# The convolution kernel's prologue in overlapping quarters, spectra formed from PSUM, x loaded ahead of the zero fill, and new step lists

## What was changed

The lists of all engines are new (below their starts and the ends that are spoken of). Angles and exponents get buffers of their own, the single counter of ScalarE's functions becomes two (sines, decays), each quarter of the taps goes to DRAM by itself, the tables of the transform are made early, the spectra take the second transform straight from PSUM, and x and the first feed-forward's weights are loaded ahead of the zero fill.

```diff
 PE_ORDER = """
-xT:0 qkv:0.0 qkv:0.1 vectors fold1 xT:1 fold2b fold2a fold3 fold4:0 fold4:1 fold4:2 qT:0.0 qT:0.1 qT:0.2 qT:0.3 qT:0.4
-qT:0.5 qkv:1.0 sc:0.0.0 qkv:1.1 sc:0.0.1 sc:0.0.2 xT:2 sc:0.0.3 sc:0.0.4 sc:0.0.5 pack sc:0.1.0 sc:0.1.1 sc:0.1.2
...
-bt:32 sd:3.4 bu:31 bt:33 bd:30 bu:32 bt:34 bd:31 bu:33 bd:32 bt:35 bu:34 bd:33 bt:36 bu:35 bd:34 bt:37 bu:36 bd:35
-bu:37 bt:38 bd:36 bt:39 bu:38 bd:37 bu:39 bt:40 bd:38 bu:40 bt:41 bd:39 su:3.5 bt:42 bd:40 bu:41 bt:43 bu:42 bu:43
-sd:3.5 bt:44 bd:41 bd:42 bt:45 bd:43 bu:44 bu:45 su:3.6 su:3.7 bd:44 bd:45 sd:3.6 sd:3.7
+xT:0 qkv:0.0 qkv:0.1 vectors fold1 xT:1 fold2b fold2a fold4:0 fold3 fold4:1 qT:0.0 qT:0.1 qT:0.2 qT:0.3 qT:0.4 qkv:1.0
+qkv:1.1 sc:0.0.0 sc:0.0.1 sc:0.0.2 xT:2 qT:0.5 pack sc:0.0.3 sc:0.0.4 sc:0.0.5 sc:0.1.0 sc:0.1.1 fold4:2 sc:0.1.2
...
+bt:40 bd:38 bu:40 bt:41 bd:39 bu:41 bt:42 bd:40 su:3.3 bu:42 bt:43 bd:41 bt:44 bu:43 sd:3.3 bu:44 bt:45 bd:42 bu:45
+bd:43 bd:44 bd:45 su:3.4 su:3.5 su:3.6 sd:3.4 sd:3.5 su:3.7 sd:3.6 sd:3.7
 """
 DVE_ORDER = """
-rms:0 vectors rroot:0 fold1 vv:0 bias fold2 parts:0 fold3 steps copies:0 fold4:0 fold4:1 fold4:2 states states2
-states3 pack rms:1 fold4:3 rroot:1 args:0.0 args:0.1 args:0.2 oT:0 y:0 parts:1 copies:1 oT:1 powers:0 y:1 evac:0.0
...
-xnorm:1 oT:8 tap y:8 parts:3 spectra copies:3 spectra2 oT:9 film:0.0 film:0.1 film:0.2 film:0.3 mod:0 y:9 oT:10
+rms:0 vectors rroot:0 fold1 bias ctabs fold2 parts:0 fold3 steps copies:0 fold4:0 fold4:1 states vv:0 states2 states3
+rms:1 pack rroot:1 args:0.0 fold4:2 args:0.1 fold4:3 args:0.2 oT:0 y:0 powers:0 parts:1 args:1.0 copies:1 args:1.1
...
+xnorm:0 tap scores:0 parts:2 xn:0 copies:2 oT:5 soften:0 spectra oT:6 y:5 y:6 film:0.0 film:0.1 film:0.2 film:0.3
 """
 POOL_ORDER = """
-begin rope:0 mask:0 angles:0 mask:1 rope:1 exps:0 mask:2 mask:3 products:0 mask:4 angles:1 mask:5 mask:6 exps:1 mask:7
...
+begin rope:0 angles:0 mask:0 exps:0 mask:1 rope:1 angles:1 products:0 mask:2 exps:1 mask:3 mask:4 angles:2 products:1
+exps:2 mask:5 angles:3 mask:6 products:2 mask:7 exps:3 products:3 mask:8 mask:9 root:0.0 mask:10 rope:2 mask:11
...
 """
@@ -333,7 +333,10 @@
             uf = tb("uf", [P, JM, IM])
             ug = tb("ug", [P, JM, IM])
             ue = tb("ue", [P, JM, IM])
-            kld = pv[:, 0:NT * D // JM, :].rearrange("p a c -> p (a c)").rearrange("p (j d) -> p j d", j=NT)
+            pe_arg = tb("pe_arg", [P, JM, JM])
+            ue_arg = tb("ue_arg", [P, JM, IM])
+            kld_rows = tb("kld_rows", [P, NT, D])
+            kld = kld_rows[:, :, :]
             ctxs = tb("ctxs", [P, DV])
             ctxT = tb("ctxT", [DV, B * G])
             ctx_rep = tb("ctx_rep", [DV, B, XH * G])
@@ -344,7 +347,7 @@
             wvT = tb("wvT", [P, DV])
             w_film = tb("w_film", [P, 4 * D])
             kbd = tb("kbd", [P, B * XH * G])
-            kij = tb("kij", [IM, JM, D])
+            kij = tb("kij", [IM, 2, JM, JM])
             wvf = tb("wvf", [DV, 4 * D])
             waves = tb("waves", [P, 2, SEQ])
             zero_rows = tb("zero_rows", [P, ZERO_ROWS * D])
@@ -401,10 +404,10 @@
         consts_ready = sem("consts_ready")
         pro_sb = sem("pro_sb")
         pro_arg = sem("pro_arg")
-        pro_fun = sem("pro_fun")
+        pro_fun, sines_ready, decays_ready = (sem(n) for n in ("pro_fun", "sines_ready", "decays_ready"))
         exponents_ready = sem("exponents_ready")
         packed, angles_ready, mixed = sem("packed"), sem("angles_ready"), sem("mixed")
-        kij_sent = sem("kij_sent")
+        kij_sent = [sem(f"kij_sent{n}") for n in range(2)]
         kld_landed = sem("kld_landed")
         kconst_ready = sem("kconst_ready")
         taps_ready = sem("taps_ready")
@@ -506,7 +509,11 @@
             load(index[:, :], t["c_index"].partition_broadcast(P), ld_s4)
             load(offs[:, :], t["c_offs"], ld_s4)
             load(dskip[:, :], t["L0_xattn_D_skip"].rearrange("(c p) -> c p", p=P), ld_s4)
-            load_x(1)
+            for b in range(1, B):
+                load_x(b)
+            load(wt[:, 0:HID], t["L0_xattn_W1"], ld_wt)
+            load(wt[:, HID:2 * HID].rearrange("p (c d) -> p c d", c=HC),
+                 t["L0_xattn_W2"].rearrange("(c p) d -> p c d", p=P), ld_wt)
             load(waves[:, 0, :], t["c_cos"][0:P, :], ld_dft)
             load(waves[:, 1, :], t["c_sin_fwd"][0:P, :], ld_dft)
             for k, name in ((NSTREAM + 1, "c_sin_inv"), (NSTREAM + 2, "c_cos")):
@@ -522,14 +529,11 @@
                 load(rows_dram[at:at + n, :].rearrange("(p n r) w -> p n (r w)", p=P, r=ZERO_ROWS),
                      zero_rows[:, :].unsqueeze(1).broadcast_to([P, n // (P * ZERO_ROWS), ZERO_ROWS * D]), blanked)
                 load(rows_dram[at + n:at + GROUP_ROWS[g], :].rearrange("(p r) w -> p (r w)", p=P), zero_rows[:, 0:(NE - 1) * D], blanked)
-            for b in range(2, B):
-                load_x(b)
-            load(wt[:, 0:HID], t["L0_xattn_W1"], ld_wt)
-            load(wt[:, HID:2 * HID].rearrange("p (c d) -> p c d", c=HC),
-                 t["L0_xattn_W2"].rearrange("(c p) d -> p c d", p=P), ld_wt)
-            sp.wait_ge(*g_freed("taps", D // JM - 1, 1))
-            load(kernel_dram.rearrange("(i j) d -> i (j d)", i=IM), kij.rearrange("i j d -> i (j d)"), kij_sent)
-            sp.wait_ge(kij_sent, 16)
+            for q in range(D // JM):
+                sp.wait_ge(*g_freed("taps", q, 1))
+                load(kernel_dram.rearrange("(i j) d -> i j d", i=IM)[:, :, JM * q:JM * (q + 1)], kij[:, q % 2, :, :], kij_sent[q % 2])
+            for n in range(2):
+                sp.wait_ge(kij_sent[n], 16 * (D // JM // 2))
             load(kld, kernel_dram.rearrange("(j p) d -> p j d", p=P), kld_landed)
             pack = pack_dram.rearrange("(e p) w -> e p w", p=P)
             for e in range(NE):
@@ -879,17 +883,18 @@
                 f(sm[:, 3, :], sm[:, 4, :], ACT.Sin, scale=TURN / 2)
                 f(sm[:, 5, :], sm[:, 4, :], ACT.Sin, scale=TURN).then_inc(pro_fun, 1)
 
-            def powers(q):
+            def sines(q):
                 if q:
                     act.wait_ge(g_full, g_done(f"taps:{q - 1}.1"))
-                act.wait_ge(pro_arg, 3 + 2 * q)
-                f(pv[:, :, :], pt[:, :, :], ACT.Sin, scale=-SIN_SCALE, bias=offs[:, 2:3]).then_inc(pro_fun, 1)
                 act.wait_ge(pro_arg, 4 + 2 * q)
+                f(pv[:, :, :], pt[:, :, :], ACT.Sin, scale=-SIN_SCALE, bias=offs[:, 2:3])
                 f(uf[:, :, :], uf[:, :, :], ACT.Sin, scale=-SIN_SCALE, bias=offs[:, 2:3])
-                f(ug[:, :, :], ug[:, :, :], ACT.Sin, scale=-SIN_SCALE, bias=offs[:, 3:4]).then_inc(pro_fun, 1)
+                f(ug[:, :, :], ug[:, :, :], ACT.Sin, scale=-SIN_SCALE, bias=offs[:, 3:4]).then_inc(sines_ready, 1)
+
+            def decays(q):
                 act.wait_ge(exponents_ready, q + 1)
-                f(pr[:, :, :], pr[:, :, :], ACT.Exp)
-                f(ue[:, :, :], ue[:, :, :], ACT.Exp).then_inc(pro_fun, 1)
+                f(pe_arg[:, :, :], pe_arg[:, :, :], ACT.Exp)
+                f(ue_arg[:, :, :], ue_arg[:, :, :], ACT.Exp).then_inc(decays_ready, 1)
 
             def xT_step(b):
                 act.wait_ge(g_full, g_done(f"xT:{b}", *([f"qkv:{b - 1}.1"] if b else [])))
@@ -974,7 +979,7 @@
                 act.dma_start(y_dram[g][P * q:P * (q + 1), :], y_blk[:, k % SLOTS, :]).then_inc(y_sent[k % SLOTS], 16)
 
             play(ACT_ORDER, {"store": store_block,
-                "states": states, "powers": powers, "xT": xT_step, "qkv": qkv_step, "qT": qT_step, "tanh": tanh, "exp": exp,
+                "states": states, "sines": sines, "decays": decays, "xT": xT_step, "qkv": qkv_step, "qT": qT_step, "tanh": tanh, "exp": exp,
                 "x1T": x1T_step, "cexp": cross_exp, "attnT": attnT_step, "gelu": gelu, "ffo": ff_out, "x2T": x2T_step,
                 "gexp": gates_exp_step, "sg": shared_gelu, "bg": block_gelu})
 
@@ -1020,7 +1025,8 @@
 
                 if q == 0:
                     pool.wait_ge(packed, 1)
-                then()
+                else:
+                    pool.wait_ge(pro_arg, 2 + 2 * q)
                 for x, a, m in ((pr, pk[:, 1, :], JM), (ue, pk32[:, 1, :], IM)):
                     last = g.tensor_tensor(x[:, :, :], a[:, JM * q:JM * (q + 1)].unsqueeze(2).broadcast_to([P, JM, m]),
                                            index[:, 0:m].unsqueeze(1).broadcast_to([P, JM, m]), ALU.mult)
@@ -1028,16 +1034,19 @@
 
             def products(q):
 
-                pool.wait_ge(pro_fun, 5 + 3 * q)
-                op(g.tensor_tensor(pv[:, :, :], pv[:, :, :], pr[:, :, :], ALU.mult))
+                pool.wait_ge(sines_ready, q + 1)
+                pool.wait_ge(decays_ready, q + 1)
+                g.tensor_tensor(pv[:, :, :], pv[:, :, :], pe_arg[:, :, :], ALU.mult)
                 pool.wait_ge(mixed, q + 1)
-                g.tensor_tensor(uf[:, :, :], uf[:, :, :], ue[:, :, :], ALU.mult).then_inc(pro_sb, 1)
-                pool.wait_ge(pro_sb, 4 + q)
```

(84 more changed lines are left out.)

116 lines of the change are left out of this document (58 added, 58 removed).

## The program it belongs to

```python
def layer(x):
    x = layernorm(x + self_attention(x))           # rope, tanh cap, causal softmax
    x = layernorm(x + xattn_s4d_ffn(x, ctx))
    x = layernorm(x + moe(x))                      # 2 shared + top 2 of 8 experts
def s4d(x, ...):
    dtA = exp(log_dt)[:, None] * A
    dC = C * (exp(dtA) - 1) / A
    powers = exp(dtA[:, :, None] * arange(L))      # L = 512, 64 states, 128 channels
    K = 2 * einsum('dn,dnl->dl', dC, powers).real
    y = irfft(rfft(x, 2 * L) * rfft(K, 2 * L))[:L]
    return y + x * D_skip
```

## Baseline

| | before |
|---|---|
| time, median of 3 (lowest to highest) | 579.54 us (575.65 to 581.82) |
| the profiled execution, its own time | 581.24 us |
| its span | 579.5 us |
| PE / DVE / ACT / POOL busy | 429.5 / 374.5 / 328.0 / 263.2 us |
| 60 to 80 us: PE / DVE / ACT busy | 9.12 / 16.63 / 18.87 us |
| 120 to 140 us | 10.46 / 18.27 / 18.51 us |
| 200 to 220 us | 14.00 / 17.42 / 17.32 us |
| 240 to 260 us | 14.07 / 17.16 / 8.04 us |
| 440 to 480 us | 35.80 / 15.23 / 19.72 us |

### Its profile

The page is one execution under the profiler, slowest core; times in us unless marked ns, Lnnn a source line. Parts: engine busy times, 40 slices in busy tenths (PEclk is TensorE's granted clock), DMA queues, the critical chain, the costliest instruction groups (busy, mean ns, idle before and its releaser), DMA issues.

```text
span 579.5 us, 9129 instructions
## 1 busy us (share of the span) xinstructions
PE 429.5 (74%) x2857; PEld 272.5 (47%) x2857; DVE 374.5 (65%) x1107; ACT 328.0 (57%) x563; POOL 263.2 (45%) x305
## 2 busy tenths in 40 slices
...
GB/s 99 170 421 220 2 1 3 0 1 0 1 2 1 1 156 195 89 2 0 2 1 0 37 2 1 36 2 0 38 235 255 303 307 196 282 284 260 315 88 41
DMA packets 43814, 58.58 MB, mean 101 GB/s; under 512 B 7531, under 2 KB 32870, under 8 KB 43750
## 3 DMA queue, kind: packets, MB, share of 16 engines
...
...
## 4 chain that ended last, share of the span: by engine, by line
PE 28%; DVE 21%; SPq 12%; POOL 11%; ACT 10%; DMA 9%; issue 9%; POOLq 0%; DVEq 0%; ACTq 0%
SPq L474 9%; PE bank_o L699 6%; DMA x_blk<-expert_rows 5%; ACT probs L917 3%; PE ring_g L777 3%; PE ring_g L579 3%; DMA x<-in_x 3%; PE ring_g L782 2%; PE ring_s L685 2%; POOL probs L1071 2%; PE ring_g L749 2%; ACT probs L923 2%; PE ring_s L850 2%; SPq L555 2%; SPq L553 2%
## 5 line engine op out<-in xcount | busy, mean ns | idle before, releaser
L917 ACT ACTIVATE probs<-ring_s 128x512 f32<-128x512 f32 (+1 forms) x192 | 87.6, 542 | 38.7 <-PE ring_s L685 36.9
L1071 POOL TENSOR_SCALAR_AFFINE_SELECT probs<-probs 128x256 f32<-128x256 f32 (+1 forms) x96 | 54.6, 601 | 96.5 <-ACT probs L923 96.5
L966 ACT ACTIVATE g_ring<-ring_s,w_blk 128x128 f32<-128x128 f32 x184 | 52.0, 372 | 57.2 <-PE ring_s L850 51.3
L685 PE MATMUL ring_s<-qT,kT 64*128 64x256 bf16 (+3 forms) x256 | 55.3, 350 | 31.5 <-ACT probs L917 29.0
L923 ACT ACTIVATE probs<-probs 128x2560 f32<-128x2560 f32 x32 | 75.1, 2345 | 0.7
L699 PE MATMUL bank_o<-probs,vv 128*32 128x128 f32 (+3 forms) x512 | 55.1, 588 | 22.8 <-POOL probs L1071 22.6
L1017 POOL TENSOR_TENSOR rstd<-var_eps,neg_half 128x4 f32<-128x4 f32 x24 | 25.1, 1047 | 83.8 <-DVE var_eps L1379 75.9
L685 PEld LDWEIGHTS ring_s<-qT,kT 64*128 64x128 bf16 x256 | 16.2, 98 | 74.5 <-ACT probs L917 54.7
L850 PE MATMUL ring_s<-xT_blk,w_blk 128*128 128x128 f32 x368 | 48.3, 277 | 1.7 <-DVE xT_blk L1682 1.7
L858 PE MATMUL ring_g<-w_blk,g_ring 128*128 128x128 f32 x368 | 48.1, 277 | 0.6 <-ACT g_ring L966 0.6
L699 PEld LDWEIGHTS bank_o<-probs,vv 128*32 128x32 f32 x512 | 20.7, 138 | 57.1 <-issue 54.6
...
## 6 DMA issues: line engine op xcount, KB each, us to landing
...
```

The costliest lines, as they stand in the source:

```text
L685: last = mm(bank[:, c:c + w], kT[64 * r:64 * r + 64, p // 2, P * j:P * (j + 1)], qT[64 * r:64 * r + 64, p, P * j:SEQ], start=True, stop=True)
L917: f(probs[:, pair % NPROB, BASE[n]:BASE[n] + WIDTH[n]], s_bank("sc", b, p, n)[:, 0:WIDTH[n]], ACT.Tanh, scale=1.0 / (CAP * float(np.sqrt(n ...
L966: last = f(g_ring[:, u % RING, P * n:P * (n + 1)], s_bank("bu", k)[:, P * n:P * (n + 1)], ACT.Gelu, bias=w_blk[:, k % SLOTS, HID + n:HID + ...
L1071: last = g.affine_select(out=v, in_=v, compare_op=ALU.is_ge, fill=0.0, base=0, pattern=[[0, v.shape[1]], [1, P]], channel_multiplier=-1)
```

## On the chip

New time over old: 0.9634, so faster.

| | before | after |
|---|---|---|
| time, median | 578.0 us (575.65 to 581.82) | 557.67 us (554.4 to 558.97) |
| ratio, 95% interval | | 0.9634 (0.9562 to 0.9705) |
| profiled execution, its span | 581.24, 579.5 us | 558.97, 556.5 us |
| PE / DVE / ACT / POOL busy | 429.5 / 374.5 / 328.0 / 263.2 us | 427.8 / 381.3 / 331.3 / 258.7 us |

A later comparison with 13 runs of the kernel before gave 554.18 us against 575.43 us, ratio 0.9598 (0.9529 to 0.9667). So 3.7 to 4.0% is gone, 20 to 23 us, while the work is the same. It is idle time that went: TensorE's, span less busy time, falls from 150.0 to 128.7 us.

A forecast was written before the change was run, and what follows sets the result against it. ScalarE was taken to bound the attention, with three stretches carrying the sum: 2.5 + 2 + 3 + 4.5 = 12 us, 579.5 - 12 = 567.5 us predicted, with 553 to 580 us holding 8 times in 10.

The forecast's parts named there:

- The middle: Overlapping quarters; taps' transform eight head pairs earlier in TensorE's list, same work, ScalarE the limit for most: 3 us gain.
- The start: Prologue: loading the third x tile before the zero fill saves 6.4 us, earlier convolution tables return 3.9: 2.5 us gain.
- the tables that leave the middle: Convolution tables removed from the chain at 211 us: another 2 us gain, since other engines only partly wait there.
- The tail: End: four shared up- and two down-projections move behind the last expert block; 5.2 us leave the path, 4.5 us taken.
- The way to the slower side: New list orders stop in-order engines before operands are ready; three 6.4 us stops cost 19 us: 586.5 us; slower by over 1%: 0.12.

## Review

### Why the prediction had the direction right and the size wrong

The prediction summed 12 us of gain; 20.3 us were measured in the first comparison and 21.3 us in the second.

**The main cause of the outcome** is where the step lists place the work that depends on the taps (FiLM, transforms, convolution, feed-forward): among earlier head pairs of the attention. With the new code and the new prologue kept, and the order of before put back for every step behind head pair 13, the kernel took 582.06 us, against 554.18 us for the changed kernel on the same chip: 27.9 us, more than the whole gain. The early taps, whose transform starts at 157 us instead of 208 to 216, only permit it. The profiles of these two runs show what the placement does. In the 120 us that follow the transform VectorE does 99.4 us of work with the new placement and 71.2 with the old, ScalarE 91.4 and 82.9. Less is then left, and the last part of the attention takes 42.2 us instead of 57.7. The first batch's convolution ends near 197 us instead of 255.

That the order behind pair 13 makes the difference is shown. That the steps behind the taps make it, and not others that moved with them, is read from these windows; the put-back also exchanged steps of the attention. At the joint of the two lists it lost time of its own as well: the first exp behind the joint starts 8.8 us later than in the changed kernel. A shift of the convolution steps alone was tried and took 646.76 us, but other steps had to move with it, so it sizes nothing.

By ratios to the kernel before, taken to 575.4 us, the gain builds up like this. The new code with the old lists: 1.001, +0.6 us. The new start of the lists added: 1.0109, +5.7 us. The new placement up to the end of the attention: 0.9801, -17.7 us. The new order after it: 0.9634 or 0.9598, another -9.6 to -11.7 us.

**The middle, taken at 3 us: the step that failed.** The prediction saw that the transform moves up by eight head pairs. It then reasoned that the work is the same and ScalarE is the limit for most of the stage, so little comes of it. ScalarE was not kept busy, and neither was VectorE: from the transform to the last exp ScalarE was idle for 55.3 of 177.5 us with the old placement and for 37.1 of 161.8 with the new one, VectorE for 58.5 and 28.3 us. The moved work filled these idle times, which the prediction did not count. By the ratios the step brought 17.7 us, not 3. The Trainium skill, Perfetto Trace Analysis, "Optimization Strategy", states that where the most-contended engine changes over time, interleaving the regimes may help. Between ScalarE and VectorE the traces agree: with the old placement ScalarE is the busier one in the first 120 us (82.9 against 71.2 us) and VectorE in the last 57.7 (47.8 against 39.2), and the new placement is 15.7 us shorter for about the same work of ScalarE.

Not every lean stretch went. From 240 to 260 us ScalarE is busy for 8.04 us before and for 8.37 after:

```profile
240.00:260.00 20.00, 14.07 (x94) 7.52 (x94) 17.16 (x46) 8.04 (x11) 7.18 (x7) 0.83 0.01 2
```

```profile
240.00:260.00 20.00, 16.03 (x100) 7.69 (x98) 16.05 (x40) 8.37 (x10) 4.80 (x6) 0.91 0.00 1
```

**What follows the attention, not in the sum but for its tail.** The prediction had no term for the order after the attention. Put behind the old first part it gives nothing (577.53 us, ratio 1.002), though this run has a wait of 13.7 us at the joint of its lists. Behind the new first part it gives 9.6 to 11.7 us. The first expert block needs the rows of the first three batches. Those of the third are scattered from 377.7 us on instead of 393.8 with the old order, the first block starts at 394.5 us instead of 412.1, and the last block's output at 532.8 instead of 540.6. So part of what the blocks win at their start is lost again in their stretch. That an order pays only with operands that are ready is what these two runs suggest.

**The start, taken at 2.5 us, and 2 us for the tables that leave the middle.** In place of this gain of 4.5 us the timed runs show a loss: +0.6 us for the code with its earlier load of x, and another +5.7 for the new start of the lists. In the profile the pieces were sized well: the wait of 6.4 us for x went, and the operands of the first head came 3.8 us later against 3.9 forecast. But the removed wait brought nothing in the timed runs of the new code with the old lists (ratio 1.001), and the net at the first exp is only 1.2 us. With the old lists this code starts its first exp at 48.4 us, with the new start at 53.1, so 4.7 us of loss stand there already. At the twelfth of the 32 exps it is 18.7 us behind (151.1 against 132.4 us), at the last one 7.2.

The prediction also left out that the overlapped prologue makes GpSimd and VectorE work at the same time. VectorE's busy total rises from 374.8 us (new code, old lists) to 383.2 us (the new start, else old lists) for the same 1,104 instructions. VectorE's timeline of the kernel after, and under it GpSimd's, show how:

```profile
29.88 0.41 DVE L1434 CAST qs<-qkv 128x512 bf16<-128x512 f32 x1
75.78 2.46 DVE L1434 CAST qs<-qkv 128x512 bf16<-128x512 f32 x1
78.17 1.28 DVE L1435 CAST k_parts<-qkv 128x128 bf16<-128x128 f32 x1
```

```profile
75.17 2.79 POOL L1039 TENSOR_TENSOR pv<-pv,pe_arg 128x1024 f32<-128x1024 f32 x1
77.92 1.45 POOL L1041 TENSOR_TENSOR uf<-uf,ue_arg 128x512 f32<-128x512 f32 x1
```

The same cast takes 0.41 us while GpSimd rests and 2.46 us beside GpSimd's product, and ends (at 78.24 us) just behind it (77.96); the next one ends with the next product. The Trainium skill, SBUF — State Buffer, "Terms", says that the two engines arbitrate for one port pair, held for a whole instruction while the other blocks. These rows agree. The old lists have such meetings too (the second batch's cast took 2.11 us there), and how much of the 5.7 us comes from them no run separates.

**Luck in the sum.** The 12 us are nearer to the measured gain than their terms are. The start and the tables were put some 11 us too high, the middle some 15 us too low, and the order after the attention, 9.6 to 11.7 us, had no term but the tail.

**The tail, taken at 4.5 us.** Four up- and two down-projections did leave the stretch before the last block. Put back, they moved the last block's output by 1.0 to 2.2 us in the profiles, and the time to 558.65 us, 1.0 or 4.5 us above the changed kernel's two medians (3.6 or 5.7 us by the ratios). TensorE's waits for expert rows, 14.3 us in the changed kernel, may take up part of what is put there. The prediction named that wait and discounted it by 0.7 us only; the size stays uncertain.

**The way to the slower side.** Engines that stop in order for a step ahead of its operands were the named risk. The run with the convolution steps shifted by four head pairs (646.76 us) shows that it is real, and the new lists avoid it: TensorE's idle time shrinks from 150.0 to 128.7 us.
